# LightGCN scores on one core: propagating user pairs in four groups of two, in turn with scores of one and a half pairs

**Trace summary.** The page is one execution under the profiler, slowest core; times in us unless marked ns, Lnnn a source line. Parts: engine busy times, 40 slices in busy tenths (PEclk is TensorE's granted clock), DMA queues, the critical chain, the costliest instruction groups (busy, mean ns, idle before and its releaser), DMA issues.

```text
span 57.5 us, 1062 instructions
## 1 busy us (share of the span) xinstructions
PE 50.3 (87%) x397; PEld 27.0 (47%) x397; DVE 25.4 (44%) x43; ACT 27.5 (48%) x56; POOL 15.3 (27%) x34
## 2 busy tenths in 40 slices
PE   3999989999699999969899999999999999996000
PEld 1349365334233323343669746554656574961000
DVE  0000405019988985094549180097008807419100
ACT  5306146579999997500003470287028717439000
POOL 2000035263687568439992000000000000000000
PEclk9999999999999999999999999999999999999999
DMA  0798999999999999999999999925991489698990
GB/s 0 199 388 254 375 384 417 411 405 407 400 398 407 398 419 416 423 427 436 414 419 436 431 404 409 394 109 217 400 409 63 191 334 400 275 403 308 382 379 10
DMA packets 5764, 19.78 MB, mean 344 GB/s; under 512 B 640, under 2 KB 1280, under 8 KB 5760
## 3 DMA queue, kind: packets, MB, share of 16 engines
q1 hardware_dynamic: 5760, 19.72, 86.9%
HBM read 13.57 MB, written 6.14 MB: 343 GB/s over the span
## 4 chain that ended last, share of the span: by engine, by line
PE 42%; DMA 21%; SPq 16%; POOL 5%; issue 4%; DVE 3%; ACT 2%; POOLq 0%
DMA R<-ratings 21%; PE PB L426 19%; PE PB L443 17%; SPq L123 12%; DVE Y L320 3%; POOL di L248 3%; PE PB L351 2%; ACT Y L165 2%; PE PB L410 2%; PE PB L398 1%; SPq L132 1%; POOL du L216 1%; SPq L129 1%; SPq L128 1%; SPq L125 1%
## 5 line engine op out<-in xcount | busy, mean ns | idle before, releaser
L165 ACT ACTIVATE Y<-R 128x750 f32<-128x750 f32 x16 | 13.3, 829 | 7.0 <-DMA R<-ratings 6.5
L320 DVE TENSOR_SCALAR Y<-PB,du 128x375 f32<-128x375 f32 x16 | 9.7, 609 | 11.9 <-PE PB L443 11.6
L351 PE MATMUL PB<-R,duEW 128*64 128x375 f32 x64 | 11.8, 488 | 0.0
L426 PE MATMUL PB<-RT,Z 125*64 125x128 f32 (+1 forms) x144 | 11.5, 311 | 0.0
L178 ACT ACTIVATE Y<-PB,du 128x375 f32<-128x375 f32 x16 | 9.2, 573 | 3.2 <-PE PB L443 2.5
L426 PEld LDWEIGHTS PB<-RT,Z 125*64 125x64 f32 x144 | 8.5, 137 | 2.7 <-issue 1.0
L172 ACT COPY U<-PB 128x128 f32<-128x128 f32 (+1 forms) x6 | 1.8, 301 | 15.0 <-PE PB L426 15.0
L274 DVE TENSOR_REDUCE Y<-R 128x750 f32<-128x1500 f32 x5 | 8.5, 1712 | 0.6 <-DMA R<-ratings 0.6
L443 PE MATMUL PB<-Vo,U 64*128 64x375 f32 x32 | 6.8, 501 | 0.0
L443 PE MATMUL PB<-Vs,U 64*128 64x375 f32 x32 | 6.5, 482 | 0.0
L351 PEld LDWEIGHTS PB<-R,duEW 128*64 128x64 f32 x64 | 3.9, 135 | 5.3 <-issue 2.7
(11 more groups left out here) (41 smaller groups left out, 27.3 us busy)
## 6 DMA issues: line engine op xcount, KB each, us to landing
RT<-ratings_T SPq DMA_DIRECT2D x8, 768.0 KB, 17.0
R<-ratings SPq DMA_DIRECT2D x16, 375.0 KB, 8.3
scores<-Y SPq DMA_DIRECT2D x6, 750.0 KB, 4.4
scores<-Y SPq DMA_DIRECT2D x4, 187.5 KB, 3.4
scores<-Y SPq DMA_DIRECT2D x2, 375.0 KB, 3.1
FT<-item_feat_T SPq DMA_DIRECT2D x1, 375.0 KB, 6.9
WET<-weights_emb_T SPq DMA_DIRECT2D x1, 320.0 KB, 3.0
WET<-weights_emb_T SPq DMA_DIRECT2D x1, 256.0 KB, 5.5
```

What stands on the lines that cost most here:

```text
L165: nc.scalar.activation(Y[:, t % 8 * ITEMS:(t % 8 + 1) * ITEMS], R[:, t, :], ACT.Identity, accum_out=rsum[:, t:t + 1]).then_inc(s_rsum, 1)
L320: nc.vector.tensor_scalar(scores_out(j, x, 1), PB[SLOTS[n % 3][1]][:, 0:HALF], du[:, 2 * j + 1:2 * j + 2], None, ALU.mult).then_inc(s_Y[1], 1)
L351: last = nc.tensor.matmul(PB[B_G][H * b:H * b + H, 0:HALF], duEW[:, t, :], R[:, t, b * HALF:(b + 1) * HALF], start=(t == 0), stop=(t == TI ...
L426: last = nc.tensor.matmul(bank[H * s:H * s + H, at:at + k * P], Z[:, c, :], RT[0:IC, first:first + k, c, s, :], start=False, stop=(c == CH ...
```

**Starting point.**

| what | value |
|---|---|
| time, median of 3 runs (range) | 58.72 us (58.57 to 58.96) |
| the profiled execution: time, span | 59.33 us, 57.5 us |
| TensorE / ScalarE / VectorE / GpSimd busy | 50.3 / 27.5 / 25.4 / 15.3 us |
| granted clock of TensorE | 1.0 throughout |
| read from HBM, written | 13.57 MB, 6.14 MB |
| six whole-pair stores issued (timeline) | 34.6 to 49.1 us |
| last eviction ends (chain of waits) | 53.45 us |
| chain that ended last, by engine | PE 42%, DMA 21%, SPq 16%, POOL 5% |

**Computes.**

```python
d_u = clip(1.0 + R.sum(axis=1), 1e-08) ** (-0.5)
d_i = clip(1.0 + R.sum(axis=0), 1e-08) ** (-0.5)
item_feats = item_feature_matrix @ feat_w + feat_b
fu = d_u[:, None] * user_emb
fi = d_i[:, None] * item_feats
support_u = d_u[:, None] * (fu + R @ fi)
support_i = d_i[:, None] * (fi + R.T @ fu)
user_out = support_u @ gcn_w + gcn_b
item_out = support_i @ gcn_w + gcn_b
return user_out @ item_out.T            # 2048 x 750
```

**Modification.** Eight pairs are propagated as four groups of two. TensorE scores one and a half pairs between two propagations; ScalarE's copies and evictions follow that order. The `start` flag of the transposes that open an accumulation bank goes to the first pair of each bank.

```diff
-    GROUPS = [(0,), (1,), (2, 3), (4, 5), (6,), (7,)]
+    GROUPS = [(0, 1), (2, 3), (4, 5), (6, 7)]
 ...
             propagated(0)
             act.wait_ge(s_V3, 1)
             nc.scalar.activation(Vo[:, :], V3[:, :], ACT.Identity, bias=gb).then_inc(s_Vo, 1)
-            propagated(1)
-            evict(0, 0)
-            evict(0, 1)
-            propagated(2)
-            for j in (1, 2):
+            for g in range(1, 4):
+                for j in range(2 * g - 2, 2 * g):
+                    evict(j, 0)
+                    if j % 2 == 1:
+                        propagated(g)
+                    evict(j, 1)
+            for j in (6, 7):
                 evict(j, 0)
                 evict(j, 1)
-            propagated(3)
-            for j in (3, 4):
-                evict(j, 0)
-                evict(j, 1)
-            propagated(4)
-            evict(5, 0)
-            evict(5, 1)
-            evict(6, 0)
-            propagated(5)
-            evict(6, 1)
-            evict(7, 0)
-            evict(7, 1)
 ...
-                                 start=(j < 2), stop=False, is_transpose=True, skip_group_check=True)
+                                 start=(j in (0, 2)), stop=False, is_transpose=True, skip_group_check=True)
 ...
             propagate(0)
-            propagate(1)
-            score(0)
-            propagate(2)
-            score(1)
-            score(2)
-            propagate(3)
-            score(3)
-            score(4)
-            propagate(4)
-            score(5)
-            score(6, (0,))
-            propagate(5)
-            score(6, (1,))
+            for g in range(1, 4):
+                score(2 * g - 2)
+                score(2 * g - 1, (0,))
+                propagate(g)
+                score(2 * g - 1, (1,))
+            score(6)
             score(7)
```

**Estimate beforehand.** From 29.76 us on TensorE, propagating and scoring in turn, was taken to bound the kernel, and behind it the stores, until 56.1 us. The sum was 58.72 + 2.1 = 60.8 us; expected were 60.7 us, range 59.8 to 61.5.

**Effect.** The kernel now needs 3.9% more time.

The changed kernel takes 61.47 us (median of 4 runs, 60.70 to 63.59) against 58.84 us for the kernel before in the same session (median of 4 runs, 58.57 to 59.30): 1.039 times as long, 95% interval 1.033 to 1.045. Forecast were 60.7 us, 59.8 to 61.5.

What follows compares the result with a forecast made beforehand.

Steps and rivals of the forecast that it cites:

- TensorE's work hardly shortens: TensorE's propagation: two single pairs took 2.62 us together or 1.46 each, a group of two 2.74; sixteen score units stay.
- A wait of about 1.2 us at the start: Start of scoring: both pairs' copy, then Vo (0.61 us), follow propagation; scoring begins near 33.7 us, about 1.2 us later.
- Five score units behind the last propagation and not three; pair 5 evicted near 51.5 us: End of TensorE's order: five units of 0.68 us follow the last propagation (ends near 50.2 us); pair 5 evicted near 51.5.
- The stores of three pairs set the end, 2.1 us later, and the delays of evictions and stores don't add: Last stores: 2.30 MB take 5.9 us, ending near 58.2 us, 2.1 us later; evictions, ending near 54.3, lie inside that.
- The rival in which scoring's start is nearly hidden and TensorE's shorter work decides (58.5 us): Start of scoring: ScalarE reaches Vo while propagation drains, stores aren't the limit; 58.5 us; chance of within 1%: 0.07.
- a delay which the forecast took as 0.9 us from eviction to movement: Last three pairs' stores: they begin some 0.9 us after pair 5's eviction, then run at 380 to 400 GB/s.

**Why the prediction was right.**

The main cause: the change makes pair 5 ready for its store 2.4 us later (issued at 51.48 us, before at 49.1), so the DMA queues, through with pairs 0 to 4, stand idle from about 50.2 to 52.2 us and then need 6 us for the last three pairs, to 58.2 us instead of 56.1. In the traces of the kernel before, of the changed kernel and of three variants (the one with Vo made first, whose stores trickled on, left aside) the profiled time lies 3.2 to 3.3 us behind the end of the stores. Two parts make up the delay, and each was measured alone. The new order of propagations and scores, which puts the last propagation ahead of the second half of pair 5, with the old six groups made the kernel 2.3% slower (1.4% to 3.2%). The wait at the start alone, with groups and order of before and ScalarE copying both first groups before it makes Vo, made it 1.9% slower (1.1% to 2.8%). The whole change: 3.9% (3.3% to 4.5%). In the traces, from the start of the first propagation to the end of the stores, the order adds 1.4 us, the wait 1.1 us (2.5 in sum) and the whole change 2.3 us.

- *TensorE's work hardly shortens.* Held. A wider group uses half as many matmuls of twice the columns. The first two pairs took 2.62 us as two groups and take 2.62 as one; the last two took 1.46 us each, apart from one another, and take 2.74 together. The sixteen score units are the same, and TensorE's busy time went from 50.3 to 50.0 us.
- *A wait of about 1.2 us at the start, since the copy of the first group comes only when both pairs are propagated and Vo stands behind it on ScalarE.* The wait held: TensorE waited 1.15 us, and with Vo made first 0.47 us. The time put on it did not: scoring began at 33.33 us (before at 32.31), and forecast was 33.7, 0.4 too late. The forecast's own terms don't make 33.7 either: 1.2 us behind 32.31 is 33.5; and propagation began 0.17 us earlier than in the trace that it was worked from. Both were carried on, to a last propagation forecast to end near 50.2 us that ended at 49.89.
- *Five score units behind the last propagation and not three; pair 5 evicted near 51.5 us.* Held: VectorE's eviction ended at 51.40 us, its store was issued at 51.48. That it came so close was partly luck: propagation had ended 0.3 us sooner than forecast, and the first unit behind it took 0.88 us and not the 0.68 that was counted.
- *The stores of three pairs set the end, 2.1 us later, and the delays of evictions and stores don't add.* Held: the last eviction ended only 0.47 us later than before (53.92 us; forecast 54.3), the end of the stores moved by 2.1 us. With pair 5's store left out and every eviction at its place, the kernel took 59.98 us, 1.5% over the kernel before, where the whole change is 3.9% over it. So the time follows the stores and not the evictions.
- *The rival in which scoring's start is nearly hidden and TensorE's shorter work decides (58.5 us)* fell: the wait of 1.15 us is in the trace, and TensorE's busy time fell by 0.3 us only.

The size came out at the upper end: 61.47 us against 60.7 (60.8 by the forecast's own sum), in a range to 61.5. To lie inside by 0.03 us is in part luck, as the four times spread from 60.70 to 63.59. The forecast added 2.1 us to a time before of 58.72; the ratio puts 2.3 us (0.039 x 58.84) on it, which is what the traces show from the first propagation on; that propagation began 0.17 us earlier in the trace of the changed kernel.

Before the stores' first packets there is a delay which the forecast took as 0.9 us from eviction to movement. In the trace of the changed kernel pair 5's last eviction ended at 51.40 us and no bytes moved up to 52.25, 0.85 us; of these, 0.77 us lie behind the start of the issue (51.48) and 0.44 behind its end. The Trainium skill, "DMA: Bandwidth & Descriptors", section "Latency and other measured facts", gives about 600 ns to the first byte for transfers whose descriptors the hardware makes, as in this queue (hardware_dynamic on the page of the profile). This trace agrees, as its two figures lie on either side.

The two regimes of TensorE's stage, propagation that feeds no store and scoring that feeds it faster than it drains, are what the order mixes. The Trainium skill, "Perfetto Trace Analysis", section "Optimization Strategy", says that where the most contended engine changes over time, interleaving the regimes may help. This case agrees, from the other side: with five score units and not three left behind the last propagation, the new order alone made the kernel 2.3% slower, and in the whole change the stores moved 0 GB/s from 51 to 52 us, where the kernel before moved 368.

**What to carry to other kernels.**

Where a producer alternates between work that yields output and work that doesn't, count the bytes that are still to be stored behind the last piece of unproductive work, and see whether the stores run dry ahead of them: here 2.31 MB were left after a gap of 2 us, and they took 6 us. Merging steps of a chain for efficiency also merges their first results; look at what consumed the first half while the second was being made (here a copy and Vo on ScalarE), because it comes onto the chain. A microsecond lost at the head of a chain without slack is paid at the end even though another resource idles in between: a wait of 0.96 us here, some 25 us ahead of the end, cost 1.9%, or 1.1 us.

**What the runs showed of the hardware.**

Some issues of stores took longer with more bytes waiting in the queue. Pair 5's store, with nothing ahead of it, was issued in 0.33 us. In the changed kernel the two issues of pair 7's outer pieces took 1.47 us together and the last store was issued at 55.79 us, 1.87 us after the last eviction (53.92). With pair 5's store left out and the evictions unmoved, they took 1.05 us and the last store went out at 54.47; that last issue itself took 0.40 us in both. It cost no time here, as the queues moved 332 to 438 GB/s all the while from 53 to 58 us. An issue that comes late can thus be a sign of the backlog and not of a late producer.
